# Layer 0's last item, x1 and its split moved towards the end of a chunk

### What is the reference?

```python
def _L0_rec_ref(input, W0, b0, W1, b1, W2, b2):
    x_vec = input                      # (512, 64, 16)
    outs = []
    for W, b in [(W0, b0), (W1, b1), (W2, b2)]:   # 128 outputs each
        z = jnp.einsum('bhd,bfd->bhfd', x_vec, input)
        B, h, f, d = z.shape
        z = z.reshape(B, h * f, d)
        x_vec = jnp.einsum('oc,bcd->bod', W, z) + b[None, :, None]
        outs.append(x_vec.sum(axis=2))
    return jnp.concatenate(outs, axis=1)
...
e = jnp.stack([tbl_0[ids[:, 0]], ...], axis=1)
z = _L0_rec_ref(e, L0_rec_W0, L0_rec_b0, L0_rec_W1, L0_rec_b1, L0_rec_W2, L0_rec_b2)
h = jnp.concatenate([z.reshape(z.shape[0], -1), dense_ctx], axis=1)
h = jnp.maximum(h @ W_top1 + b_top1, 0.0)
h = jnp.maximum(h @ W_top2 + b_top2, 0.0)
y = h @ W_top3
```

### What was edited?

Four constants move. Item 8 of layer 0 is issued after unit 54 and not 51. ScalarE makes x1h behind batch 13 and not 12, VectorE splits it behind batch 14 and not 13, in chunks 1 to 14 (chunk 0 has places of its own). The 16 pieces of the last layer went after units 42, 43, 44, 46 and so on to 62, and now go after 43, 44, 45, 46, 48, 49, 50, 51, 53, 54, 55, 56, 58, 59, 60 and 62. The last of them stay where they were.

```diff
-ITEM_AFTER = {1: 0, 6: 1, 11: 2, 16: 3, 22: 4, 29: 5, 37: 6, 44: 7, 51: 8}
+ITEM_AFTER = {1: 0, 6: 1, 11: 2, 16: 3, 22: 4, 29: 5, 37: 6, 44: 7, 54: 8}
...
-W2_AFTER = [42 + 4 * p // 3 for p in range(W2P)]
+W2_AFTER = [43 + 19 * p // 15 for p in range(W2P)]
...
-X1_AFTER = 12
-SPLIT_X1_AFTER = 13
+X1_AFTER = 13
+SPLIT_X1_AFTER = 14
```

### What did one profiled run look like?

The page is one execution under the profiler, slowest core; times in us unless marked ns, Lnnn a source line. Parts: engine busy times, 40 slices in busy tenths (PEclk is TensorE's granted clock), DMA queues, the critical chain, the costliest instruction groups (busy, mean ns, idle before and its releaser), DMA issues. The chain is left out here.

```text
span 1140.1 us, 17525 instructions
## 1 busy us (share of the span) xinstructions
PE 1098.9 (96%) x4518; PEld 767.0 (67%) x4518; DVE 855.8 (75%) x1508; ACT 904.8 (79%) x3242; POOL 683.7 (60%) x612
## 2 busy tenths in 40 slices
PE   1899999999999999999999999999999999999999
PEld 0675576676767767666667867666676876666746
DVE  3596989788885678888786577888787577878950
ACT  1586788888986689898988589888888678889942
POOL 7888988876675447768584365858676422333320
PEclk9999999999999999999999999999999999999989
DMA  6736333324334333333334523333343523312020
GB/s 224 196 93 154 96 89 80 90 70 102 99 101 125 101 86 77 86 78 89 89 102 108 141 76 87 76 86 77 86 113 85 164 61 84 83 29 86 1 110 1
DMA packets 53496, 107.82 MB, mean 95 GB/s; under 512 B 11505, under 2 KB 25201, under 8 KB 52498
## 3 DMA queue, kind: packets, MB, share of 16 engines
q1 hardware_dynamic: 36994, 87.71, 28.9%
q10 hardware_dynamic: 8208, 16.86, 4.7%
q0 software_dynamic: 8192, 2.11, 2.0%
HBM read 102.44 MB, written 4.20 MB: 94 GB/s over the span
## 5 line engine op out<-in xcount | busy, mean ns | idle before, releaser
L532 ACT ACTIVATE batch_sb<-y_act_ps,x0t_sb 128x128 f32<-128x128 f32 x3040 | 814.9, 437 | 145.6 <-PE y_act_ps L869 140.4
L416 POOL TENSOR_TENSOR acc<-acc 128x768 f32<-128x768 f32 (+2 forms) x192 | 247.1, 1287 | 332.6 <-DVE acc L736 290.8
L709 DVE SCALAR_TENSOR_TENSOR batch_sb<-y_dve_ps,x0t_sb,batch_sb 128x128 f32<-128x128 f32 x1024 | 286.9, 342 | 193.7 <-PE y_dve_ps L869 188.4
L402 POOL DMA_INDIRECT xg<-in_table,rows_chunk x256 | 337.8, 1319 | 71.2 <-issue 64.1
L865 PE MATMUL y_act_ps<-w1h,x1h 128*128 128x512 f32 x768 | 350.2, 456 | 7.4 <-DVE x1l L651 3.4
L869 PE MATMUL y_act_ps<-w1h,x1l 128*128 128x512 f32 x768 | 301.7, 393 | 0.0
L867 PE MATMUL y_act_ps<-w1l,x1h 128*128 128x512 f32 x768 | 300.4, 391 | 0.0
L772 PE MATMUL acc<-z,w_sb 128*128 128x512 f32 x510 | 241.5, 593 | 1.9 <-DVE z L642 1.9
L736 DVE TENSOR_TENSOR acc<-acc,batch_sb 128x1536 f32<-128x1536 f32 x120 | 213.4, 1778 | 7.4 <-ACT batch_sb L532 0.6
L865 PEld LDWEIGHTS y_act_ps<-w1h,x1h 128*128 128x128 f32 x768 | 144.5, 188 | 77.4 <-ACT batch_sb L532 27.6
L867 PEld LDWEIGHTS y_act_ps<-w1l,x1h 128*128 128x128 f32 x768 | 144.8, 189 | 47.7 <-issue 24.0
(11 more groups left out here) (82 smaller groups left out, 628.4 us busy)
## 6 DMA issues: line engine op xcount, KB each, us to landing
xs<-x_scratch SPq DMA_DIRECT2D x256, 256.0 KB, 3.9
w_sb<-in_w ACTq DMA_DIRECT2D x52, 256.0 KB, 3.9
g_sb<-in_w SPq DMA_DIRECT2D x2, 2048.0 KB, 11.3
xg<-in_table,rows_chunk POOLq DMA_INDIRECT x256, 5.5
x_scratch<-xg SPq DMA_DIRECT2D x64, 64.0 KB
xi<-x_scratch SPq DMA_DIRECT2D x30, 128.0 KB, 2.8
xs<-x_scratch SPq DMA_DIRECT2D x30, 128.0 KB, 2.8
batch_sb<-in_w ACTq DMA_DIRECT2D x3, 1024.0 KB, 6.9
```

Of the source, the lines that this page charges most:

```text
L402: nc.gpsimd.indirect_dma_start(out=xg[:, s, j * DIM:(j + 1) * DIM], out_offset=None, in_=table, in_offset=bass.IndirectOffsetOnAxis(ap=row ...
L416: nc.gpsimd.tensor_tensor(acc[:, par, 0:width, :], acc[:, par, 0:width, :], acc[:, par, width:2 * width, :], ALU.add).then_inc(folded, 1)
L532: last = nc.scalar.activation(batch_sb[:, b, i, n * H:(n + 1) * H], y_act_ps[i][:, n * H:(n + 1) * H], ACT.Copy, scale=scale_of(par, q, f))
L709: last = nc.vector.scalar_tensor_tensor(out=slot, in0=y_dve_ps[j % 2][:, n * H:(n + 1) * H], scalar=scale_of(par, q, f), in1=slot, op0=ALU ...
```

### How fast was the old version?

| what | value |
|---|---|
| median of 3 runs | 1139.37 us (1135.01 to 1139.53) |
| profiled execution, its span | 1141.91 us, 1140.1 us |
| granted TensorE clock, mean | 0.996 |
| TensorE busy | 1098.9 us (96%) |
| ScalarE busy | 904.8 us (79%) |
| VectorE busy | 855.8 us (75%) |
| GpSimd busy | 683.7 us (60%) |

### What was expected?

TensorE was taken to bound the kernel; 11 chunks x (0.75 us wait for the split - 0.25 us shorter stalls) = 5.5 us slower gave 1145 us, range 1135 to 1151.

### What happened to the run time?

The edit cost 3.2% of the run time.

The changed kernel took 1174.31 us (1169.06 to 1176.36) against 1137.28 us for the kernel before (the median of four executions; three of them gave the 1139.37 us of the table above), a ratio of 1.0325 with a 95% interval of 1.0284 to 1.0366. It is 37 us slower, where 6 were forecast and 1151 us was the upper end of the range.

A forecast was written before the change was run, and what follows sets the result against it.

The forecast's parts named there:

- That the split would come too late, and not at the boundaries behind the last layer's matmuls: Chunk boundaries: x1's split ends 0.75 us behind the next chunk's start at 11; three behind last-layer chunks neither gain nor lose.
- The chain of two batches' products and sums and the split: VectorE at a chunk's end, from unit 55 ready at 1037.46: 1.13 + 1.76 + 1.13 + 1.76 + 0.74 = 6.52 us, ending 1043.98.
- That one boundary stands for all eleven: Chunk boundaries: 0.75 us wait, read in the one chunk shown, less 0.25 us, taken for 11 chunks: 5.5 us.
- That a wait costs only its own length: TensorE at 11 chunk boundaries: each counted as 0.75 us of waiting less 0.25 us, with no term for the clock.
- something came back: Chunk boundaries: ScalarE's 0.49 us idle before x1h goes and TensorE's eviction stalls (27.6 us) shorten; 0.25 us per chunk taken.
- The rival on the faster side: Chunk ends: ScalarE paces them, x1l waits only replace eviction stalls; 7 us gained, 1132.5 us; faster by over 0.5%: 0.17.
- 0.49 us of idle time per chunk: ScalarE idle for item 8 before x1h; the rival has this gained in 14 chunks, 7 us.

### Why was the prediction wrong?

**The main cause.** VectorE works in program order, and the change put x1's split behind one more batch, so TensorE stood still at nearly every chunk boundary until x1l was written. Its waits for x1l rose from 3.4 to 23.8 us. Of the rest of the loss of 37 us, some 10 us are a lower clock of TensorE, behind some of these waits and at the kernel's end. With the split alone put back the kernel took 1131.9 us instead of 1174.3 us; with the split alone moved in the old kernel it took 1171.7 us, against 1134.6 us for the old kernel on that occasion.

**That the split would come too late, and not at the boundaries behind the last layer's matmuls: right.** The prediction had TensorE wait at 11 boundaries, and 11 of 14 waited. The chain of two batches' products and sums and the split, 6.52 us, was measured again to the hundredth at the last boundary, where TensorE waited 0.97 us (0.75 forecast, the rest being the step from the split's end to the matmul and a boundary that came a little sooner).

**That one boundary stands for all eleven: this step failed.** The forecast took a wait of 0.75 us at each of 11 boundaries, less 0.25 us for shorter stalls on evictions, 5.5 us in all. The price of 0.75 us was read at the boundary ahead of the last chunk, the only one without layer 0's item 2 on VectorE behind batch 14, since no chunk follows the last. The program shows it (`MAKE_ITEM_AFTER` has 14: 2). Elsewhere this product adds 1.14 us to the chain, and nine waits are 2.02 to 2.04 us. With this product moved behind the split the nine waits were 1.08 to 1.14 us, all waits for x1l 12.6 us, and the kernel took 1159.8 us.

At the first changed boundary the wait was 4.45 us. There batch 13's sum took 4.00 us on VectorE instead of 1.76, beside a fold on GpSimd, whose first three adds took 5.96 us instead of 3.47. The Trainium skill (SBUF — State Buffer, Who interferes with whom) states that a VectorE instruction with two SBUF inputs contends with a GpSimd instruction that reads SBUF. The two durations agree with it, and so does the run with item 2 moved: there the fold's first three adds had ended before batch 13's sum began, the sum took 2.06 us and the wait was 1.33 us. No run moved the fold alone.

**That a wait costs only its own length: this step failed too.** The forecast put nothing in its sum for the clock. Behind some waits the granted clock fell to 1.2 GHz: at the one of 4.45 us, and at two of the nine of 2.0 us, while the other seven left it at 2.4 GHz. By the mean clock, (1 - 0.987) x 1172.2 = 15.2 us were lost, against (1 - 0.996) x 1140.1 = 4.6 us before: 10.7 us more, an estimate to 1 us, as the mean clock is rounded. By stretches of the trace the shortfall is 15.4 us: 3.4 at the wait of 4.45 us, 1.7 behind each of the two of 2.0 us, 1.7 near 106 us behind a wait of 2.69 us for an item's product, and 6.9 at the end. Before it is 5.1 us: 1.7 behind the wait of 3.17 us ahead of chunk 1, and 3.4 at the end. So 6.8 us of the additional shortfall lie at the late split and 3.5 us at the end of the kernel. The end's stretches, before and changed (length, busy time of TensorE, weight loads, VectorE, ScalarE and GpSimd, granted clock, share and rate of the DMA):

```profile
1090.00:1095.00 5.00, 5.00 (x18) 2.70 (x16) 4.91 (x10) 3.47 (x14) 0.08 (x1) 1.00 0.00 0
1095.00:1100.00 5.00, 5.00 (x7) 1.17 (x6) 3.24 (x9) 0.00 (x0) 1.56 (x1) 0.64 0.15 26
1100.00:1105.00 5.00, 5.00 (x11) 1.76 (x11) 0.42 (x1) 1.05 (x2) 2.60 (x5) 0.68 0.98 405
```

```profile
1120.00:1125.00 5.00, 3.13 (x7) 0.88 (x6) 4.88 (x12) 0.41 (x2) 0.00 (x0) 0.97 0.00 0
1125.00:1130.00 5.00, 5.00 (x6) 1.50 (x6) 0.36 (x1) 0.00 (x0) 4.15 (x5) 0.50 0.72 262
1130.00:1135.00 5.00, 5.00 (x9) 1.47 (x8) 0.43 (x1) 1.05 (x2) 0.00 (x0) 0.50 0.87 367
1135.00:1140.00 5.00, 5.00 (x14) 2.33 (x15) 0.00 (x0) 0.00 (x0) 0.00 (x0) 0.66 0.00 0
```

The clock's shortfall in these is 5 x (0.36 + 0.32) = 3.4 us before and 5 x (0.03 + 0.50 + 0.50 + 0.34) = 6.9 us changed. With the split pushed one batch further the waits were 67.2 us in 14 places, and the mean clock 0.966. The Trainium skill (TensorE: Matmul & The Clock Gate, HAM oscillation — how this bites in real kernels) describes a loop whose waits send the clock down each time anew, each time at half speed for a while. The trace with the split pushed one batch further agrees: a stretch at 1.2 GHz stands behind each of its 14 waits of 3.76 to 7.35 us.

**What else the constant placed: not seen.** The constant that places the split also sets where the last chunk adds the bias to x1's sums, for which the first perceptron matmul waits. That made TensorE wait 1.9 us. With this addition alone put back the kernel took 1164.2 us instead of 1174.3; by the clocks of the executions the rest of these 10 us is clock, and how much of that the wait caused is open.

**The sum.** In the profiled executions 20.4 us of waits for x1l, 1.9 us at the end and 10.7 us of clock are 33.0 us, and the spans differ by 32.1 us (1172.2 - 1140.1). As forecast, something came back: ScalarE's idle time before x1h fell from 12.2 to 3.4 us, and TensorE's stalls on evictions from 27.6 to 21.4 us. The forecast had set 2.75 us against the waits for it. What came back is not in the 33.0 us, so the account is good to some 5 us, and no better.

**The rival on the faster side** was that the chunk's end is paced by ScalarE, so that waits for x1l only replace stalls on evictions. Stalls of 6.2 us went, against 20.4 us of new waits. The other three moves without the split gave 0.9983 of the time before, interval 0.9963 to 1.0002, where 7 us of gain would have been 0.994. It is refuted as the way to a faster kernel. Its 0.49 us of idle time per chunk, too, was read at the last boundary alone: over the run ScalarE's idle time before x1h was 12.2 us in 15 places, 0.8 us each.

### What carries over to other kernels?

When an instruction moves in an in-order engine's program, add up everything that now stands before it, at every kind of boundary: first, middle, behind a special chunk, last. The last iteration is the worst place to read a price, because it leaves out work for a next one. Search every use of the constant that moves, and count a wait of an otherwise full TensorE as its length plus what the clock may do behind it.

### What was not expected of the hardware?

Waits of about 2 us, most of them once in some 65 us of nearly gapless work, sufficed to send the clock to 1.2 GHz in some cases: in two of nine in the changed kernel, in two of nine (1.99 to 2.02 us) with the bias addition put back, and in none of nine (1.85 to 2.06 us) with the split alone moved, so in 4 of 27. Waits of 0.98 to 1.33 us did so in none of eleven, with item 2 moved. The five waits of 3.16 to 4.45 us in four of the traces all did, and so did all 14 of 3.76 us or more with the split behind batch 15. Equal waits in one execution had different outcomes, which would explain why a kernel that has them scatters more (argued, not shown by itself): with only the last chunk's bias addition put back the four times lie between 1159.96 and 1172.37 us, while 13 executions of the kernel before, on one occasion, lie between 1133.94 and 1137.81 us.

The sparse end of the kernel is at 1.2 GHz for a stretch in some executions and not in others. With the split put back behind batch 13 the profiled execution stayed at 2.4 GHz (mean clock 1.000), with the same matmuls at its end, where the kernel before had 6.8 us at 1.2 GHz and the changed one 13.7 us.
